# New orders for all engines in the attention part of a fused attention and expert block, with k and q made half a step earlier

### What is the reference?

```python
q = split_heads(layernorm(x) @ Wq.T + bq)
k = split_heads(ctx @ Wk.T + bk)
v = split_heads(ctx @ Wv.T + bv)
scores = (einsum('bhqd,bhkd->bhqk', q, k) * tau + delta) / sqrt(16)
a = einsum('bhqk,bhkd->bhqd', softmax(scores), v)
x = x + merge_heads(a) @ Wo.T + bo
xn = layernorm(x)
r = xn @ Wr + br                       # 8 scores, the 2 best are kept
w = softmax(where(top2_mask(r), r, -inf))
h = gelu(einsum('td,edp->etp', xn, W1) + b1)
y = einsum('etp,epd->etd', h, W2) + b2
out = x + einsum('te,etd->td', w, y)
```

### What does the change do?

The pipeline runs its steps from -1 to G + 3 where it ran from 0 to G + 1. The lists of all five engines are in new orders. On TensorE, `turn_ctx`, `project_k`, `turn_x` and `project_q` of group t + 1 all stand in step t; before, those of q stood in step t + 1. SyncE stores the parts of k and of q before it loads either stack, with a store of x1 between; before, it loaded the k stacks directly behind the wait for the k store. The waits that free banks 6 and 7 of PSUM stand in two helpers, the exponentials wait for each quarter of the value products by itself, and there are 12 fill products in a full step where there were 14. The diff, of the long step functions of ScalarE, VectorE and TensorE the new lists only:

```diff
         def attention_steps(eng, step):
-            for t in range(3):
+            for t in range(-1, 3):
                 step(t, t % 2)
             with eng.Fori(1, 3) as i:
                 step(i * 2 + 1, 1)
                 step(i * 2 + 2, 0)
-            for t in range(G - 1, G + 2):
+            for t in range(G - 1, G + 4):
                 step(t, t % 2)
-        def batch_in(t, bb, late):
-            return not known(t) or 0 <= 2 * t - 2 + bb - late < B
+        def batch_in(t, k):
+            return not known(t) or 0 <= 2 * t + k < B
         def expert_steps(eng, step):
...
                     sp.dma_start(dram[p, :, :, r].rearrange("j a i n -> (j a) i n"),
                                  qkc[:, n, :, :].rearrange("p k n -> p (k n)")).then_inc(s[name], 16)
-            def load_stacks(dst, dram, p):
+            def load_stacks(g, dst, dram, p):
+                wait(sp, "st_ps", 8 * (g - 1))
                 for par in range(2):
                     sp.dma_start(dst[64 * par:64 * par + 3 * DK, p, :, :].rearrange("p (j c) n -> p j (c n)", c=2),
                                  dram[p, :, par].rearrange("j r i n -> (r i) j n")).then_inc(stack_ready[p], 16)
...
                 store_parts(k_dram, p, (2, 3, 2), "k_stored")
             def step(t, p):
-                if known(t) and t == 0:
-                    store_k(t, p)
+                q = 1 - p
+                if batch_in(t, -5):
+                    put_x1(2 * t - 5, 1)
                 if has(t, 0, G - 1):
                     load_ctx(t + 1)
-                if has(t, 0, G):
-                    load_deltas(t, p)
-                    own_wait(sp, "k_stored", 48 * (t + 1))
-                    load_stacks(KS, k_dram, p)
+                if batch_in(t, -6):
+                    put_xn2(2 * t - 6, 0)
+                if batch_in(t, -5):
+                    put_xn2(2 * t - 5, 1)
                 if has(t, 1, E):
                     load_w(t, 1)
-                if batch_in(t, 0, 2):
-                    put_xn2(2 * t - 4, 0)
+                if has(t, 0, E):
+                    load_w(t, 2)
                 if has(t, 0, G):
+                    store_k(t, p)
                     sp.wait_ge(s["ql_ready"], t + 1)
                     store_parts(q_dram, p, (0, 0, 1), "q_stored")
+                if batch_in(t, -4):
+                    put_x1(2 * t - 4, 0)
+                if has(t, 0, G):
+                    own_wait(sp, "k_stored", 48 * (t + 1))
+                    load_stacks(t, KS, k_dram, p)
                     sp.wait_ge(s["ones_ready"], 1)
                     own_wait(sp, "q_stored", 48 * (t + 1))
-                    load_stacks(QS, q_dram, p)
-                if batch_in(t, 0, 1):
-                    put_x1(2 * t - 3, 1)
+                    load_stacks(t, QS, q_dram, p)
+                if has(t, 0, E):
+                    load_w(t, 3)
                 if has(t, 0, G - 1):
                     load_x(t + 1)
-                if has(t, 0, E):
-                    load_w(t, 2)
-                if batch_in(t, 1, 2):
-                    put_xn2(2 * t - 3, 1)
-                if has(t, 0, E):
-                    load_w(t, 3)
-                if batch_in(t, 1, 1):
-                    put_x1(2 * t - 2, 0)
-                if has(t, 0, G - 1):
-                    store_k(t + 1, 1 - p)
                 if has(t, 0, E - 1):
                     load_w(t + 1, 0)
+                if has(t, -1, G - 1):
+                    load_deltas(t + 1, q)
             attention_steps(sp, step)
             sp.wait_ge(s["w_lo"], 4 * E)
...
+                if batch_in(t, -4):
+                    rstd_2(2 * t - 4)
+                if has(t, 0, G):
+                    piece_lo(t, 1)
+                    piece_lo(t, 2)
+                    x_plus_bo(t, p)
+                if batch_in(t, -1):
+                    exp_lo(2 * t - 1, 0)
+                if batch_in(t, -3):
+                    rstd_2(2 * t - 3)
+                if has(t, 0, G):
+                    piece_lo(t, 3)
+                if has(t, 0, G - 1):
+                    rstd_1(t + 1)
+                if has(t, -1, G - 1):
+                    piece_lo(t + 1, 0)
+                if batch_in(t, 0):
+                    exp_lo(2 * t, 0)
...
             def exps(b, u):
-                if u in (0, 3):
-                    wait(act, ("pv_used", "po_ps")[u // 3], b)
+                if u == 3:
+                    wait(act, "po_ps", b)
+                else:
+                    wait(act, "pv_used", 3 * (b - 1) + u + 1)
                 wait(act, pl_ready[(u + 2) % 4], b + u // 2)
                 act.wait_ge(s["st_ps"], 4 * b + u + 1)
                 act.activation(P32[:, u % 2, :], psST[u % 2][:, :], ACT.Exp)
                 act.activation(PH[:, 4 * u:4 * u + 4, :], psST[u % 2][:, :].rearrange("p (h n) -> p h n", h=4), ACT.Exp)\
                     .then_inc(s["exp_done"], 1)
+            def maxima_T(b):
+                act.wait_ge(s["mT_ps"], b + 1)
+                copy(mT[:, :], pM[:, :]).then_inc(s["mT_ready"], 1)
             def oT_out(b):
                 act.wait_ge(s["oT_ps"], b + 1)
                 copy(oT[:, :, :], pT6).then_inc(s["o_ready"], 1)
...
+                q = 1 - p
+                if has(t, 1, G + 1):
+                    piece_hi(t - 1, 2)
+                    v_hi(t - 1, q)
+                if batch_in(t, -3):
+                    exps(2 * t - 3, 0)
+                    exps(2 * t - 3, 1)
+                if has(t, 0, G):
+                    ctx_out(t)
+                if batch_in(t, -6):
+                    xn2_T(2 * t - 6)
+                if batch_in(t, -4):
+                    oT_out(2 * t - 4)
+                if has(t, 1, G + 1):
+                    piece_hi(t - 1, 3)
+                if batch_in(t, -3):
+                    exps(2 * t - 3, 2)
+                    exps(2 * t - 3, 3)
+                if batch_in(t, -2):
+                    maxima_T(2 * t - 2)
+                if has(t, 0, G):
+                    piece_hi(t, 0)
+                    qk_hi(t, 2, pB, "k")
+                    x_out(t)
+                if batch_in(t, -2):
+                    exps(2 * t - 2, 0)
+                    exps(2 * t - 2, 1)
+                if has(t, 0, G):
+                    qk_hi(t, 0, pA, "q")
+                    piece_hi(t, 1)
+                if batch_in(t, -5):
+                    xn2_T(2 * t - 5)
+                if batch_in(t, -2):
+                    exps(2 * t - 2, 2)
+                if batch_in(t, -3):
+                    oT_out(2 * t - 3)
+                if batch_in(t, -2):
+                    exps(2 * t - 2, 3)
+                if batch_in(t, -1):
+                    maxima_T(2 * t - 1)
...
+                if batch_in(t, -5):
+                    ln_2(2 * t - 5, 1)
+                if batch_in(t, -2):
+                    maxima(2 * t - 2, 3)
+                if has(t, 1, G):
+                    ln_1_stats(t)
+                if batch_in(t, -2):
+                    maxima(2 * t - 2, 2)
+                    maxima_out(2 * t - 2)
+                if batch_in(t, -3):
+                    exp_lo(2 * t - 3, 2)
+                if has(t, 1, G):
+                    ln_1(t)
+                if batch_in(t, -4):
+                    residual(2 * t - 4, 0, p)
+                if has(t, 0, G):
+                    qk_lo(t, 2, pB, "k")
+                if batch_in(t, -3):
+                    exp_lo(2 * t - 3, 3)
+                if batch_in(t, -1):
+                    maxima(2 * t - 1, 1)
+                if batch_in(t, -6):
+                    score(2 * t - 6)
+                if batch_in(t, -1):
+                    maxima(2 * t - 1, 0)
+                if batch_in(t, -2):
+                    exp_lo(2 * t - 2, 1)
+                if has(t, 0, G):
+                    qk_lo(t, 0, pA, "q")
+                if batch_in(t, -3):
+                    heads_out(2 * t - 3)
+                if batch_in(t, -1):
+                    maxima(2 * t - 1, 3)
+                    maxima(2 * t - 1, 2)
+                    maxima_out(2 * t - 1)
+                if batch_in(t, -2):
+                    exp_lo(2 * t - 2, 2)
+                if batch_in(t, -4):
+                    ln_2(2 * t - 4, 0)
+                if batch_in(t, -3):
+                    residual(2 * t - 3, 1, p)
+                if batch_in(t, -2):
+                    exp_lo(2 * t - 2, 3)
+                if batch_in(t, -5):
+                    score(2 * t - 5)
+                if has(t, 0, G):
+                    v_lo(t, p)
+                if batch_in(t, -2):
+                    heads_out(2 * t - 2)
+                if batch_in(t, 0):
+                    maxima(2 * t, 0)
+                    maxima(2 * t, 1)
+                if batch_in(t, -1):
+                    exp_lo(2 * t - 1, 1)
...
             def project_k(g):
                 pe.wait_ge(s["cc_ready"], g + 1)
+                if known(g) and g == 0:
+                    pe.wait_ge(s["tau_ready"], 1)
```

(148 more changed lines are left out.)

83 lines of the change are left out of this document (removed).

### What did one profiled run look like?

One profiled execution on the slowest core, in us unless ns is written; L12 is line 12 of the kernel. 1 busy time (PEld: TensorE's weight loads), 2 busy tenths in 40 slices (PEclk: granted clock), 3 DMA queues, 4 the chain that ended last, 5 costly groups with the idle time before them and its releaser, 6 DMA issues.

```text
span 585.7 us, 13764 instructions
## 1 busy us (share of the span) xinstructions
PE 464.4 (79%) x4527; PEld 376.7 (64%) x4528; DVE 325.2 (56%) x632; ACT 243.3 (42%) x510; POOL 256.4 (44%) x268
## 2 busy tenths in 40 slices
PE   3546777777777787776438999999999999999960
PEld 2424555555555555555226888888888888889850
DVE  6115657768585958586483554554554554554520
ACT  2314636464554545474004433533533533533510
POOL 6223535454544444461106255545545545544332
PEclk9956879798989989897559999999999999999995
DMA  4454546373737373541202122233223233232221
GB/s 124 152 151 126 173 110 198 117 203 103 193 106 190 105 194 115 174 115 35 98 0 73 23 46 49 49 45 47 52 45 45 53 45 45 54 46 46 26 24 24
DMA packets 44491, 52.99 MB, mean 90 GB/s; under 512 B 4488, under 2 KB 40808, under 8 KB 44328
## 3 DMA queue, kind: packets, MB, share of 16 engines
q1 hardware_dynamic: 35624, 40.46, 24.1%
q0 software_dynamic: 8832, 12.06, 12.7%
HBM read 35.72 MB, written 16.79 MB: 90 GB/s over the span
## 4 chain that ended last, share of the span: by engine, by line
PE 63%; DVE 16%; DMA 9%; issue 4%; ACT 3%; SPq 2%; POOL 1%; DVEq 0%; ACTq 0%; POOLq 0%
PE bank L995 21%; PE bank L1290 20%; PE bank L1037 4%; DVE mm L755 3%; PE bank L1050 3%; DVE mx L747 3%; DMA QK<-q_dram 2%; ACT PT L580 2%; PE bank L1268 2%; PE bank L1120 2%; DMA q_dram<-qkc 2%; PE bank L1076 2%; DVE rs L705 1%; DVE PT L762 1%; DMA out_dram<-xn,wr 1%
## 5 line engine op out<-in xcount | busy, mean ns | idle before, releaser
L1290 PE MATMUL bank<-w2h,QK 128*128 x736 | 124.1, 273 | 0.0
L995 PE MATMUL bank<-xc,w1h 128*128 128x256 f16 x736 | 121.8, 273 | 0.0
L995 PE MATMUL bank<-xc,w1l 128*128 128x256 f16 x368 | 100.3, 273 | 0.0
L1290 PE MATMUL bank<-w2l,QK 128*128 x368 | 100.3, 273 | 0.0
L667 ACT ACTIVATE PT<-bank,bcols 128x256 f32<-128x256 f32 x184 | 73.5, 475 | 12.4 <-PE bank L995 12.1
L1290 PEld LDWEIGHTS bank<-w2h,QK 128*128 128x128 f16 x736 | 72.0, 98 | 8.3
L995 PEld LDWEIGHTS bank<-xc,w1h 128*128 x736 | 72.0, 98 | 8.1
L976 DVE TENSOR_TENSOR QK<-PT,QK 128x512 f16<-128x512 f32 x92 | 63.7, 692 | 7.6
L762 DVE TENSOR_TENSOR PT<-PT 128x512 f16<-128x512 f32 x48 | 36.8, 767 | 40.4 <-ACT PT L580 40.4
L520 POOL DMA_INDIRECT out_dram<-x,wr x24 | 39.1, 1631 | 42.5 <-DMA out_dram<-x,wr 34.6
L747 DVE TENSOR_REDUCE mx<-bank 128x4 f32<-128x512 f32 x64 | 43.3, 681 | 22.4 <-PE bank L1077 22.4
(11 more groups left out here) (171 smaller groups left out, 815.8 us busy)
## 6 DMA issues: line engine op xcount, KB each, us to landing
stage<-in_L_ffn_W_dram SPq DMA_DIRECT2D x32, 512.0 KB, 4.7
k_dram<-qkc SPq DMA_DIRECT2D x24, 128.0 KB
QK<-k_dram SPq DMA_DIRECT2D x16, 192.0 KB
q_dram<-qkc SPq DMA_DIRECT2D x24, 128.0 KB
QK<-q_dram SPq DMA_DIRECT2D x16, 192.0 KB
xn_dram<-xn SPq DMA_DIRECT2D x17, 128.0 KB, 3.1
xin<-in_x_dram SPq DMA_DIRECT2D x8, 256.0 KB, 3.3
cin<-in_ctx_dram SPq DMA_DIRECT2D x8, 256.0 KB, 5.4
```

The costliest lines, as they stand in the source:

```text
L995: ins = pe.matmul(ps, lhs(a, k), rhs(b_, k), start=first and k == 0 and i == 0, stop=last and k == KT - 1 and i == 2)
L1290: ins = pe.matmul(ps, (hh, hl)[a][p][:, c, i * P:(i + 1) * P], (w2h, w2l)[b_][:, bass.ds(e2 * (FC * D) + c * D, D)], start=(c == 0 and a = ...
```

### What were the times without the change?

| what | value |
|---|---|
| time, median of 3 runs | 590.2 us (587.38 to 591.13) |
| the profiled execution | 587.38 us, span 585.7 us |
| mean granted TensorE clock | 0.897 of full speed |
| TensorE matmuls busy | 464.4 us (79% of the span) |
| VectorE busy | 325.2 us (56%) |
| ScalarE busy | 243.3 us (42%) |
| GpSimd busy | 256.4 us (44%) |

### Faster or slower?

The kernel now needs 8.4% less time.

The changed kernel takes 538.61 us (median of 4 runs, 535.45 to 541.73), beside 588.79 us of the kernel before in the same comparison. The ratio is 0.916 with a 95% interval of 0.9073 to 0.9247: about 49 us less. The forecast was 573 us.

What follows compares the result with a forecast made beforehand. The prediction found no engine full in the attention part and took TensorE's waits, mostly at handovers with VectorE, as the loss to recover: 590.2 - 21 (half the waits) + 4 (longer run in and out) = 573 us, range 556 to 592 us.

Steps and rivals of the forecast that it cites:

- the expert part only shifted: In the expert part behind the attention part: it should shift in time and not shrink.
- I take back half of the waits, about 3 us in a step: TensorE's waits in an attention step, about 6.6 us of 30.64 us: half go, over 7 steps 21 us.
- The transfers matter less than the handovers between TensorE and VectorE: In the attention part, TensorE waits 29.6 us for negated maxima, 17.1 us for q stacks, 14.3 us of it at the start.
- The round trip of q "removed from the loop": In the loop of one group, the change removes q's trip through DRAM, 3.34 + 4.88 us on the chain.
- The stretched pieces: Some handovers between TensorE and VectorE are stretched, as the 2.15 us piece of the maxima on the chain; no gain priced.
- 4 us given back at the start and the end: At the pipeline's run in and out: the longer run costs 4 us.

### Why was the prediction wrong?

The forecast was 573 us, faster; measured were 538.6 us. The direction was right, and the gain was about three times the forecast.

- **Where the gain lies.** The forecast had it in the attention part, with the expert part only shifted. That held: the attention part ends near 238 us where it ended near 287 us, and the rest takes about 299 us in both.
- **"I take back half of the waits, about 3 us in a step".** The waits meant are TensorE's, 6.6 us of a 30.6 us step, most of them for the negated maxima, which were to be halved by other work between a maximum and its use. This is the step that failed, by its size. A step fell from 30.6 to 24.0 us, by 6.6 us. From 60 to 180 us TensorE was busy 91.97 of 120 us before and 105.81 of 120 us after. In a step of 30.6 us that is 23.5 us of work and 7.1 us idle, in one of 24.0 us it is 21.2 us and 2.8 us. So 4.3 us of idle time went, and 2.3 us of busy time, which the forecast had held fixed. Nearly all of the wait for the maxima went and not half of it: 29.6 to 1.0 us over the attention part. The busy time fell for about the same number of products in a step (262 and 266), at a granted clock that was 0.87 before and 0.94 after in that stretch. A higher clock by itself did not bring the gain: unread products put into TensorE's waits in the kernel before raised the clock from 0.87 to 0.93, and the time only fell to 0.993 (0.9893 to 0.9968) of what it was. What the clock is worth in the changed kernel was not tested.
- **"The transfers matter less than the handovers between TensorE and VectorE".** This held for the waits of the kernel before alone (29.6 us for the maxima, 2.8 us for the q stacks beyond the first load), and misled on the change. The two limits lay close behind each other. In the kernel before itself, the store and the load of q stand on the chain in the first three steps, one of which the forecast's own rows show. With GpSimd's low weight pieces cut to 16 columns, which removes the stretches of VectorE's negations, the wait for the maxima fell to 3.9 us and the time by only 17.6 us, since the loop of q through DRAM then closed at every step, at 28.3 us on average. In the changed kernel this same loop closes at 24.0 us on average, and it sets the step.
- **The round trip of q "removed from the loop".** It was not removed. The load of 3.84 us stands on the chain in all eight steps of the changed kernel and the store of 4.77 us in seven; what shrank is what lies around them. With GpSimd's weight pieces cut in both kernels, TensorE's part of the loop, from the first product on new stacks to the end of q's next projection, takes 10.4 us in the new order and 14.4 us in the old.
- **The stretched pieces.** These are small VectorE operations that take as long as the GpSimd weight piece beside them. The forecast named one and priced none. Cutting GpSimd's weight pieces, which takes out the stretches and 61 us of GpSimd's work, is worth 17.6 us in the kernel before and 12.0 us in the changed one. So fewer stretches explain 6 to 8 us of the gain at most, hardly more than the noise of these comparisons.
- **4 us given back at the start and the end.** Nothing of it is seen: seven steps at 6.6 us are 46 us of the 49 us.

The main cause of the measured outcome is the new order as a whole, which shortens a step from 30.6 to 24.0 us: with GpSimd's weight pieces cut in both kernels, the new order is still worth some 41 of the 49 us (567.3 against 526.6 us). Two placements in it carry much of this: if either is taken back, about half of the gain is gone. With q projected about 3 us of TensorE's work later, the changed kernel takes 565.2 us in place of 538.6 us. With the k stacks loaded ahead of q's store in SyncE's queue, which delays that store by 4.2 us, it takes 562.0 us, and a step takes 27.3 us: by its chain, q's store then stands behind the store of k (4.34 us) and a GpSimd weight piece (2.13 us) in every step. For the later projection no trace shows where its time is lost. The earlier projection is not enough by itself: with it alone, the kernel before fell by 8.7 us, and with the weight pieces cut as well it fell no further than with the pieces cut alone (567.0 and 567.3 us). What holds that mixed kernel at 27.3 us a step is, by its chain, TensorE, busy 91% of the time at a clock of 0.82. With seven unread products more in a step the clock rose to 0.96 and the time stayed at 566.6 us; now the loop of q held the step at 27.4 us, with q's store issued 2.3 us after q was ready, behind a k store that SyncE waits for, and landing in 7.2 us. Whether the queue's new order there would bring it to the changed kernel's time was not tried, and so the share of each list in the 41 us stays open.

### What carries over to other kernels?

Before pricing a new order, find the second limit behind the one that the waits show: here the wait for the maxima hid a loop through DRAM that, with that wait nearly gone, was only 2 us a step shorter (28.3 us in place of 30.6 us). For a value that goes out to DRAM and back once in a step, add up the whole loop (the first reader, the work up to the next projection, copies, store, load) in either order; of 4.2 us by which the store was delayed here, 3.3 us were paid in every step. In a queue that issues transfers in order, look for a store that stands behind a load that waits: here the load of the k stacks ahead of q's store cost 23.4 us of run time.

### What did the runs show of the hardware?

- A VectorE operation on 32 columns took 2.14 us in place of 0.18 us when it started 0.02 us behind a GpSimd operation of 2.12 us. Cutting such GpSimd operations from 1024 to 16 columns took 17.6 us from the run time of the kernel before, by the stretches and by GpSimd's shorter work together.
- In the kernel before with GpSimd's weight pieces cut and q projected earlier, the granted clock of TensorE rose from 0.82 to 0.96 with seven more products in a step, and the time stayed (566.99 and 566.55 us). TensorE's busy time shrank from 108.72 to 102.40 us of 120, with more matmuls. At 0.82 the chain was mostly TensorE's own work, at 0.96 mostly transfers: a busy share of 91% did not mean that a faster TensorE would shorten the time.
- The three stores of q, 128 KB each, took 3.1 to 5.5 us from the last issue to their landing, in the chains of the kernels before and after and of the two with the weight pieces cut, and up to 7.3 us in the one with seven more products. For a transfer that GpSimd issues, the Trainium skill's page "DMA: Bandwidth & Descriptors", section "Anatomy of one DMA — SWDGE (gpsimd) path", puts most of the fixed time of about 2 us into the confirmation that the last byte has landed. SyncE issues these stores, and no run here separates that part.
